# Token mixer: the end of a step in the order of array forms, and the next input projection's wait split

### What is the reference?

```python
x = embedding[tokens] + pos_enc                     # (16, 256, 192)
for l in range(4):
    h = layernorm(x) * g + b
    u, v = split(h @ Win.T + b_in)                  # 192 channels each
    uc = dwconv_causal(u, convw, 4 taps) + convb
    delta = softplus(uc @ Wd.T + bd)
    Bm, Cm = uc @ WB.T + bB, uc @ WC.T + bC
    h_t = h_(t-1) * exp(-delta_t) + uc_t * Bm_t     # scan over the tokens
    y_t = sum over channels of h_t * Cm_t           # one number for a token
    x = x + (y * sigmoid(v)) @ Wout.T + bout
```

### Which lines change?

At the end of a step the C products and the output projection are cut by form. Before, the order was: transposes of the 128 channels (full), C full, C row tiles, C column tiles, the 64-channel transposes (`tail_transposes`, column tiles), output projection full, output projection row tiles. After, it is: transposes of the 128 channels, C full, output projection full, C row tiles, output projection row tiles, C column tiles, `tail_transposes`. Besides, `uv_part` waits for the first piece of `hTt` only, and for the second one just ahead of the products that read it. The arithmetic and the number of instructions of each kind stay.

```diff
@@ -1655,7 +1655,7 @@
                 pe.matmul(o, w(0), x(0), start=True, stop=False)
                 return pe.matmul(o, w(1), x(1), start=False, stop=True)
 
-            def wo_part(j, par):
+            def wo_main(j, par):
                 pe.wait_ge(s_wout, (j // NG + 1) * 16)
                 pe.wait_ge(s_uve, 9 * j + 9)
                 wait(pe, s_res, GT * j)
@@ -1663,6 +1663,8 @@
                     for b in range(2):
                         pe.matmul(banks[:, 6 + b, i * D:(i + 1) * D], sv[par][:, b, i * P:(i + 1) * P], wout[:, 0:D],
                                   start=i == 0, stop=False)
+
+            def wo_tail(par):
                 for i in range(2):
                     for b in range(2):
                         r = slice(b * DV, (b + 1) * DV)
@@ -1683,7 +1685,7 @@
                                         start=False, stop=i == 1 and b == 1)
                 ins.then_inc(s_yp, 1)
 
-            def two_projections(a, w, x, s_tile, count):
+            def two_projections(a, w, x, s_tile, count, remainders=None):
 
                 for n in range(2):
                     for b in range(2):
@@ -1692,6 +1694,8 @@
                 for b in range(2):
                     pe.matmul(banks[:, a + 2, b * S:(b + 1) * S], w[:, (2 + b) * P:(3 + b) * P], x[:, b, :],
                               start=b == 0, stop=False)
+                if remainders:
+                    pe.wait_ge(*remainders)
                 places = [[(a + 2, 0, 6), (a, 0, 4), (a, 1, 5)], [(a + 1, 0, 4), (a + 1, 1, 5), (a + 2, 1, 6)]]
                 for n in range(3):
                     for b in range(2):
@@ -1706,34 +1710,37 @@
                             ins.then_inc(s_tile, 1)
                 return ins
 
-            def one_projection(a, w, x):
-
+            def c_main(par):
+                a, w, x = 3 * (1 - par), wzbc[:, 7 * P:], uc[par]
                 for b in range(2):
                     pe.matmul(banks[:, a + b, 0:S], w[:, 0:P], x[:, b, :], start=True, stop=False)
                 pe.matmul(banks[:, a + 2, 0:S], w[:, D + P:D + 2 * P], x[:, 2, :], start=True, stop=False)
+
+            def c_tail(par):
+                a, w, x = 3 * (1 - par), wzbc[:, 7 * P:], uc[par]
                 for b in range(2):
                     r = slice(b * DV, (b + 1) * DV)
                     pe.matmul(banks[:, a + b, 0:S], w[r, D:D + P], x[r, 2, :], start=False, stop=True)
+
+            def c_columns(par):
+                a, w, x = 3 * (1 - par), wzbc[:, 7 * P:], uc[par]
                 for b in range(2):
                     r = slice(b * DV, (b + 1) * DV)
                     ins = pe.matmul(banks[r, a + 2, 0:S], w[:, P:D], x[:, b, :], start=False, stop=True)
-                return ins
+                ins.then_inc(s_cpp, 1)
 
             def uv_part(j, par):
                 pe.wait_ge(s_win, (j // NG + 1) * 16)
-                pe.wait_ge(s_hT, 2 * j + 2)
+                pe.wait_ge(s_hT, 2 * j + 1)
                 if not isinstance(j, int) or j >= 2:
                     pe.wait_ge(s_ze, 6 * (j - 1))
-                two_projections(3 * par, win, hTt, s_uvt, j + 1).then_inc(s_uvp, 1)
+                two_projections(3 * par, win, hTt, s_uvt, j + 1, (s_hT, 2 * j + 2)).then_inc(s_uvp, 1)
 
             def zb_part(j, par):
                 pe.wait_ge(s_wzbc, (j // NG + 1) * 16)
                 pe.wait_ge(s_conv, 6 * j + 6)
                 wait(pe, s_ce, 2 * j)
                 two_projections(3 * par, wzbc, uc[par], s_zbt, j + 1).then_inc(s_zp, 1)
-
-            def c_part(j, par):
-                one_projection(3 * (1 - par), wzbc[:, 7 * P:], uc[par]).then_inc(s_cpp, 1)
 
             def transposes(q, a):
                 pe.wait_ge(s_xn, (q + 1) * GT)
@@ -1762,11 +1769,13 @@
                 if -1 in on:
                     transposes(j + 1, 3 * par)
                 if 1 in on:
-                    c_part(j - 1, 1 - par)
+                    c_main(1 - par)
+                    wo_main(j - 1, 1 - par)
+                    c_tail(1 - par)
+                    wo_tail(1 - par)
+                    c_columns(1 - par)
                 if -1 in on:
                     tail_transposes(3 * par)
-                if 1 in on:
-                    wo_part(j - 1, 1 - par)
             pe.wait_ge(s_ones, 5)
             run_tok(pe, step)
```

### Where does the old version spend its time?

One profiled execution on the slowest core, in us unless ns is written; L12 is line 12 of the kernel. 1 busy time (PEld: TensorE's weight loads), 2 busy tenths in 40 slices (PEclk: granted clock), 3 DMA queues, 4 the chain that ended last, 5 costly groups with the idle time before them and its releaser, 6 DMA issues.

```text
span 1765.9 us, 31729 instructions
## 1 busy us (share of the span) xinstructions
PE 1571.7 (89%) x11420; PEld 1124.4 (64%) x11420; DVE 930.7 (53%) x2095; ACT 749.7 (42%) x1528; POOL 337.4 (19%) x292
## 2 busy tenths in 40 slices
PE   1999999999998999999987976556799999889997
PEld 1777777777776777777765542225465566555676
DVE  3676666767663566666666721114456666543210
ACT  2677777777773222222224520101245555424220
POOL 5421111111110344444431200001000100002110
PEclk9899999999997999999997888896799999969999
DMA  9200000000000000000002069991151110000001
GB/s 268 57 9 20 12 0 30 0 0 30 0 1 18 1 1 1 1 0 0 1 1 108 1 243 415 416 416 62 23 187 26 23 23 19 19 3 2 25 18 28
DMA packets 39170, 110.76 MB, mean 63 GB/s; under 512 B 8467, under 2 KB 17651, under 8 KB 38899
## 3 DMA queue, kind: packets, MB, share of 16 engines
q1 hardware_dynamic: 35251, 104.97, 16.6%
q0 software_dynamic: 1536, 3.15, 1.0%
q10 hardware_dynamic: 2304, 1.57, 0.3%
HBM read 98.58 MB, written 4.72 MB: 58 GB/s over the span
## 4 chain that ended last, share of the span: by engine, by line
PE 74%; issue 13%; DVE 5%; ACT 2%; POOL 2%; DMA 1%; SPq 1%; DVEq 0%; ACTq 0%; POOLq 0%
PE banks L1690 7%; PE banks L1655 7%; PE banks L1656 6%; PE banks L1703 5%; PE banks L1783 5%; PE banks L2209 4%; PE banks L1827 3%; PE banks L1693 3%; PE banks L2084 3%; PE banks L1664 2%; PE banks L1790 2%; PE banks L2101 2%; PE banks L2111 2%; PE banks L1856 2%; PE banks L1682 2%
## 5 line engine op out<-in xcount | busy, mean ns | idle before, releaser
L692 POOL TENSOR_TENSOR arena<-arena 128x512 f32<-128x512 f32 x96 | 123.1, 1304 | 245.0 <-DVE arena L892 245.0
L892 DVE TENSOR_TENSOR arena<-banks,w_arena 128x1024 f32<-128x1024 f32 x96 | 112.9, 1217 | 104.1 <-PE banks L1790 96.2
L1562 ACT ACTIVATE arena<-banks 128x512 f32<-128x512 f32 x192 | 99.1, 602 | 112.8 <-PE banks L2101 112.8
L1137 DVE TENSOR_REDUCE w_arena<-banks 128x8 f32<-128x2048 f32 x48 | 110.1, 2293 | 69.8 <-PE banks L2084 69.7
L433 POOL TENSOR_TENSOR rstd<-vare,mhalf 128x4 f32<-128x4 f32 x64 | 65.5, 1023 | 355.6 <-DVE vare L429 352.6
L676 POOL TENSOR_TENSOR X<-X,w_arena (+1 forms) x32 | 59.4, 1857 | 367.2 <-ACT xn L1373 367.2
L1348 ACT ACTIVATE arena<-banks,w_arena 64x256 f32<-64x256 f32 (+1 forms) x192 | 100.7, 542 | 32.6 <-PE banks L1703 29.3
L833 DVE SCALAR_TENSOR_TENSOR arena<-arena,w_arena 128x512 f32<-128x512 f32 x192 | 106.2, 614 | 0.3
L1783 PE MATMUL banks<-hT,w_arena 128*128 128x256 f32 x384 | 98.4, 400 | 0.6 <-ACT hT L1392 0.6
L1655 PE MATMUL banks<-hT,w_arena 96*128 96x512 f32 (+1 forms) x160 | 88.4, 635 | 2.3 <-ACT hT L1383 1.6
L1328 ACT ACTIVATE arena<-banks,w_arena 64x256 f32<-64x256 f32 (+1 forms) x96 | 48.5, 539 | 87.9 <-PE banks L1703 87.1
(11 more groups left out here) (292 smaller groups left out, 3316.3 us busy)
## 6 DMA issues: line engine op xcount, KB each, us to landing
fc_of_four_slots<-in_fc SPq DMA_DIRECT2D x24, 768.0 KB, 16.3
fc_of_four_slots<-in_fc SPq DMA_DIRECT2D x32, 576.0 KB, 15.9
w_arena<-in_fc SPq DMA_DIRECT2D x24, 768.0 KB, 16.3
w_arena<-in_fc SPq DMA_DIRECT2D x32, 576.0 KB, 15.5
arena<-w_arena SPq DMA_DIRECT2D x192, 32.0 KB, 2.0
w_arena<-in_wzbc SPq DMA_DIRECT2D x4, 672.0 KB, 3.9
fc_of_four_slots<-in_atom_in SPq DMA_DIRECT2D x3, 768.0 KB, 11.2
fc_of_four_slots<-in_atom_out SPq DMA_DIRECT2D x4, 576.0 KB, 13.0
```

The lines of the kernel that those rows point to most:

```text
L692: pool.tensor_tensor(x, x, sins[:, :, 1 - c, :], op).then_inc(s_radd, 1)
L892: dve.tensor_tensor(dst.rearrange("p b c t -> p (b c) t"), src, tab(table), ALU.mult).then_inc(s_rot, 1)
L1137: dve.reduce_max(nmax.rearrange("p m (i r) -> p i m r", i=HQ)[:, :, :, 0], banks[:, 0:HQ, :].rearrange("p i (m n) -> p i m n", m=2), AX_X, ...
L1562: act.activation(pT[par][:, i, :, :], banks[:, HQ + i, :].rearrange("p (m n) -> p m n", m=2), ACT.Exp).then_inc(s_ex, 1)
```

### How long did it take before?

| | before |
|---|---|
| median of 3 runs | 1768.53 us |
| lowest, highest | 1762.25, 1774.18 us |
| profiled execution: own time / span | 1768.06 / 1765.9 us |
| mean granted clock of TensorE | 0.94 |
| TensorE (PE) busy | 1571.7 us, 89% |
| VectorE (DVE) busy | 930.7 us, 53% |
| ScalarE (ACT) busy | 749.7 us, 42% |
| GpSimd (POOL) busy | 337.4 us, 19% |

### What happened to the run time?

Slower: a run takes 1.7% more time than it did.

| | before | changed |
|---|---|---|
| median of the first comparison | 1765.39 us (4 runs) | 1799.68 us (4 runs) |
| lowest, highest | 1760.0, 1774.18 us | 1786.36, 1801.77 us |
| ratio, 95% interval | | 1.0173 [1.0128, 1.0218] |
| span of the profiled execution | 1765.9 us | 1796.0 us |
| mean granted clock | 0.94 | 0.938 |

The account below looks back on a forecast made before the run. TensorE was taken as the mixer's limit: a wait of 0.9 to 1.0 us less 0.2 to 0.3 us for switches, say 0.7 us in 30 steps, adds 21 us, giving 1790 us, slower by 1.2%, range 1778 to 1804 us.

Parts of the forecast that it names:

- The next input projection can start only about 1.0 us after the transposes end: Mixer, step end: 0.30 us to ScalarE's start plus about 0.68 us for its first piece, with no work behind the transposes.
- an early step in which TensorE waits 1.43 us for both instructions: Mixer, early step without output projection: its 1.43 us wait less 0.56 us gives 0.87 us, read as showing the same wait.
- Two form switches are worth 0.3 us: Mixer, C products and output projection: the change removes two array-form switches a step, some 0.15 us each.
- Net 0.7 us a step in 30 steps, 21 us: Mixer: added wait of 0.9 to 1.0 us less 0.2 to 0.3 us of switches, in steps with transposes and output projection.
- The split wait takes off only the second piece: Mixer, input projection: awaiting only the operand's first piece saves just ScalarE's shorter second piece, 0.56 us.
- The rest of the step moves with the input projection: Mixer: the rest hangs on the input projection's start; the later C evacuation keeps over a microsecond before the row sums.
- strongest way to the other side: Mixer: gap half hidden and a switch costing 0.33 us, so steps gain 0.2 us each and the kernel takes 1763 us.

### Why was the prediction right, and where its terms were off?

The prediction was 1790 us, slower by 1.2%, within 1778 to 1804 us. The kernel took 1799.7 us, and 1793.0 us in a second comparison: ratios 1.0173 [1.0128, 1.0218] and 1.0163 [1.0115, 1.0211]. That is 34 and 30 us more than the kernel before, where the prediction added 21 us. The mixer, of which alone it speaks, holds 24 us of that; another 10 us arise in the attention, which it did not foresee, and in the profiled execution the other parts take 4 us off. So the mechanism was right. That the mixer's 24 us are so close to the 21 is partly luck, as two misses have opposite signs, and the total is further off for a reason outside the forecast.

The main cause is a new wait on the path that sets the time. The 64-channel transposes were moved to the end of the step. ScalarE starts to turn the transposes into the next input projection's operand only when they and the C products are done, and no matmul was left to run meanwhile. TensorE, which had not stood still in the steady part of the mixer, now does so for 1.20 us in every step. Counted from the start of the last transposes to the start of the next product, that passage costs 1.28 us more than before, the grouping by form gives 0.40 us back, and a step takes 16.66 us in place of 15.80: 24 us over the steady steps of the profiled execution. Three changes to this kernel, each run by itself, show that it is this wait and not the order of the forms. With the output projection's row tiles put back behind the transposes, 0.35 us of idle time were left and a step took 16.02 us. With the input projection made to wait for ScalarE's second instruction too (the shared block of channels), the period grew by exactly as much as the idle time, 0.46 us. With the same number of form switches as in the changed kernel but the whole output projection behind the transposes, the idle time was gone, a step took 15.40 us and the kernel 1749.1 us, ratio 0.9926 [0.9892, 0.9959] to the kernel before.

- "The next input projection can start only about 1.0 us after the transposes end": the mechanism was right, the size too small. The idle time is 1.20 us: 0.30 us from the transposes' end to ScalarE's start, 0.78 us for its first instruction and 0.13 us until TensorE starts again (411.02, 411.32, 412.10, 412.23 us). The prediction took 0.68 us for that instruction, the 1.24 us of both less the 0.56 us of the shorter. But the two overlap in part, and the first alone lasts 0.78 us, the longest duration in the row that was read. It left the way back to TensorE out altogether. As a check it had read an early step in which TensorE waits 1.43 us for both instructions. That step is no model for the steady one, where a wait for both was 1.66 us: its matmuls ran at about half the pace (eight records in 3.71 us against 1.99 us, though the rows give a granted clock of 1.00 there), and ScalarE starts 0.05 us after the transposes' modelled end and not 0.30 us. In the changed kernel the same early step waits 0.97 us, the steady ones 1.20 us.
- "Two form switches are worth 0.3 us": they gave 0.40 us, 0.20 each, both in the changed kernel and in the one with the whole output projection behind the transposes. The estimate compared the output projection's groups with the input projection's first eight records, 1.83 us, as if these were free of a switch. They follow one themselves: with full products ahead of them, in the second of these kernels, they take 1.73 us. By that pace the output projection's groups would take 1.30 and 0.65 us, and the 1.50 and 0.85 us that they took before hold 0.20 us of switching each. The kernel with one switch less, only the output projection's row tiles behind the transposes, agrees: its C products and full output projection take 3.81 us where they took 4.01.
- "Net 0.7 us a step in 30 steps, 21 us": 0.86 us in the steady steps and 24 us in all. The two misses, some +0.3 us in the wait and -0.1 us in the switches, have opposite signs.
- "The split wait takes off only the second piece": right. Waiting for both instructions with the changed order cost 0.46 us a step more; the prediction had taken 0.56 us. Put alone into the kernel before, the split changed nothing, ratio 1.0015 [0.998, 1.005].
- "The rest of the step moves with the input projection": right. The C evacuation now ends 1.27 us after the input projection starts, and the row sums, which start 4.27 us after it, have no idle time ahead of them.
- Its strongest way to the other side, a gap half hidden and switches worth 0.33 us each, 1763 us, was wrong in both: the gap is exposed in full, and a switch is worth 0.20 us.
- Not foreseen: 10 us in the attention, a part that the change doesn't touch. The attention takes 381 to 382 us in both profiles of the changed kernel and in that of the one that also waits for ScalarE's second instruction, and 371 to 372 us in the profiles of the kernel before and of the three others. Its cause stays open.

Why doesn't ScalarE take the 128-channel transposes early, as they are done 5 us before it starts? They lie in the same banks as the C products of the same step, and the kernel makes ScalarE wait for both. The Trainium skill, "PSUM — Partial Sum Buffer", section "PSUM bank collisions raise a hardware error", gives a reason for such a wait: TensorE writing and ScalarE reading the same bank and quadrant (32 partitions) at once is an error, even at other columns. No run here shows the collision. What the runs show is that an order can keep to it and still hide the wait: with the whole output projection behind the transposes ScalarE starts 0.35 us after the C row tiles end, and that is early enough. The kernel waits for more than this rule asks, though. By the code, nothing writes the two banks of ScalarE's first instruction after the C row tiles, and in the changed kernel these end at 409.36 us, 1.96 us before ScalarE starts. No run let ScalarE begin its first instruction there.

### What carries over to other kernels?

When work is regrouped on an engine that is never idle, look first for what each moved piece was hiding: here 2.35 us of output projection hid a trip through ScalarE and back. Cost such a trip with every leg, the releaser's end to ScalarE's start, the duration of that instruction alone, and its end to the waiting engine's start, all from records of the steady stretch. A grouping that saves switches can often be had with the producer early and independent work last, since sums may accumulate in either order; the same three switches a step gave 1.7% slower or 0.7% faster here.

### What did the runs show of the hardware?

A change of array form between float32 matmuls cost 0.20 us on average at the full clock of 2.4 GHz (0.40 us for two, in two kernels, and 0.20 us for one in a third, by the starts of the groups). The Trainium skill, "TensorE: Matmul & The Clock Gate", section "Step-by-step: what each phase is for", says that the drain of one matmul overlaps the fill of the next. The traces agree for one form after itself: eight full passes of 256 columns behind other full ones take 1.73 us to the next group, 0.22 us each, while the record of one lasts 0.38 us. Where the form changes they show the loss; no run shows what it is made of.

An idle time of 1.20 us in every 16.66 us left the granted clock where it was. The stretches of the steady mixer, before and after (us, then busy us and instructions of TensorE, weight load, VectorE, ScalarE, GpSimd, then granted clock, DMA share, GB/s):

```profile
300.00:400.00 100.00, 100.00 (x650) 77.54 (x649) 69.22 (x154) 76.78 (x149) 16.98 (x12) 1.00 0.03 9
```

```profile
300.00:400.00 100.00, 92.80 (x614) 74.33 (x614) 68.06 (x151) 71.94 (x138) 16.94 (x13) 1.00 0.03 9
```

The attention's 10 us come together with more fetching of instructions. In the changed kernel TensorE stood still for 4.44 us with no releaser ("issue"), and after it the clock was at 0.50, the lower level of 1.2 GHz, for some 10 us. The timeline and the stretches of the changed kernel there, and its queue of instruction blocks (packets, MB, share of 16 engines) between 1370 and 1440 us; before, the same stretch of the attention, 20 us earlier, has 2 packets of this queue:

```profile
1406.15 2.08 PE L2093 MATMUL banks<-arena 17*128 17x256 f32 x14 [4.44 <-issue]
```

```profile
1395.00:1402.00 7.00, 6.71 (x80) 4.89 (x74) 3.74 (x6) 4.11 (x9) 0.00 (x0) 1.00 0.16 34
1402.00:1407.00 5.00, 0.85 (x8) 0.79 (x12) 0.00 (x0) 1.92 (x4) 0.00 (x0) 0.73 0.01 3
1407.00:1412.00 5.00, 4.57 (x29) 1.72 (x26) 2.20 (x1) 0.38 (x1) 0.00 (x0) 0.50 0.00 0
1412.00:1417.00 5.00, 5.00 (x12) 2.81 (x11) 0.51 (x2) 0.68 (x1) 0.00 (x0) 0.50 0.02 3
```

```profile
q8 instruction: 8, 0.13, 0.9%
```

Three of the packets fall into the stall (1401 to 1407 us). Over the whole execution that queue moved 61 packets in the profiles that have the stall and 52 in those that don't, and the nine more of the changed kernel lie in the attention, 28 packets against 19 before. The Trainium skill, "Advanced Engine Details and Errata", section "ISA Cache", gives a cache line of 16 KB for instructions; the rows agree, as nine packets more moved 0.15 MB more. Why this order of the mixer makes the attention's code be fetched there stays open. The number of instructions doesn't decide it: the old order with the split wait alone has 31753, as the changed kernel, and no stall, and the changed order that waits for both pieces has 31729, as the kernel before, and the stall. No run took the code's place apart from its timing.
